# Output projection in three float32r passes instead of fp32 matmuls, in a fused attention and feed-forward block

## The diff under test

`wo` is loaded into `wo_raw`. ScalarE copies it, two heads at a time, to a float32r tile `wo_hi`, and GpSimd subtracts that from the raw weights to get `wo_lo`. The output of the attention, which ScalarE copied from its PSUM bank to `oT`, is copied to a float32r `oT_hi`, and VectorE subtracts it from the bank to get `oT_lo`. The projection then has three float32r matmuls for each head. The bank of the attention output is free for the next unit once `oT_lo` is made. The order of the instructions of all engines is another one, in the prologue, the loop bodies and the tail; the key transposes of groups 2 and 3 and the feed-forward parts take other places in the steps, and `k_row` shares its memory with other tiles.

```diff
+        wo_raw = sb("wo_raw", [P, 2, WOC, C])
+        wo_hi = sb("wo_hi", [P, 2, WOC, C], F32R)
+        wo_lo = sb("wo_lo", [P, 2, WOC, C], F32R)
...
             def load_wo(k):
                 if k >= 2:
-                    sp.wait_ge(wo_done, WOC // 2 * (k - 1))
+                    sp.wait_ge(wo_lo_done, RT * (k - 1))
...
             def weighted_values(n):
-                    pe.wait_ge(oT_done, n)
+                    pe.wait_ge(oT_lo_done, n)
...
             def out_proj(n):
-                pe.wait_ge(wo_in[k % 2], 16 * (k // 2 + 1))
-                pe.wait_ge(oT_done, n + 1)
+                pe.wait_ge(wo_hi_done, RT * (k + 1))
+                pe.wait_ge(wo_lo_done, RT * (k + 1))
+                pe.wait_ge(oT_hi_done, n + 1)
+                pe.wait_ge(oT_lo_done, n + 1)
...
                 for h in range(HU):
-                    mm = pe.matmul(bank_y[:, c * C:(c + 1) * C], oT[:, n % 2, h], wo_sb[:, k % 2, h],
-                                   start=(n == 0 and h == 0), stop=(n >= NP - RT and h == HU - 1), skip_group_check=True)
+                    y, first, last = bank_y[:, c * C:(c + 1) * C], n == 0 and h == 0, n >= NP - RT and h == HU - 1
+                    pe.matmul(y, oT_hi[:, n % 2, h], wo_hi[:, k % 2, h], start=first, stop=False, skip_group_check=True)
+                    pe.matmul(y, oT_hi[:, n % 2, h], wo_lo[:, k % 2, h], start=False, stop=False, skip_group_check=True)
+                    mm = pe.matmul(y, oT_lo[:, n % 2, h], wo_hi[:, k % 2, h], start=False, stop=last, skip_group_check=True)
...
             def body(t):                                   # TensorE
                 scores(t + 1, 3)
                 scores(t + 1, 2)
+                scores(t + 1, 0)
                 transposes(t, 0)
-                scores(t + 1, 0)
+                q_transposes(t + 2)
                 transposes(t, 1)
-                q_transposes(t + 2)
                 weighted_values(t - 1)
                 scores(t + 1, 1)
+                q_proj(t + 4)
+                transposes(t, 2)
                 part(middle.get(t))
                 out_proj(t - 2)
-                transposes(t, 2)
-                q_proj(t + 4)
                 part(end.get(t))
...
+            def oT_low(n):                                 # VectorE, last in each step
+                dve.wait_ge(oT_hi_done, n + 1)
+                dst, hi = (t[:, n % 2].rearrange("p h (i r) -> p h i r", r=G) for t in (oT_lo, oT_hi))
+                src = bank_o[:].rearrange("p (i h r) -> p h i r", h=HU, r=G)
+                dve.tensor_tensor(dst, src, hi.bitcast(F32), ALU.subtract).then_inc(oT_lo_done, 1)
...
+            def wo_high(k, part):                          # ScalarE
+                act.wait_ge(wo_in[k % 2], 16 * (k // 2 + 1))
+                if k >= 2:
+                    act.wait_ge(wo_done, RT * (k - 1))
+                h = slice(2 * part, 2 * part + 2)
+                act.activation(wo_hi[:, k % 2, h], wo_raw[:, k % 2, h], ACT.Copy).then_inc(wo_hi_done, 1)
...
+            x_copy(0)                                      # ScalarE, prologue
             x_own(1)
-            x_copy(0)
             x_own(0)
...
+            def wo_low(k, part):                           # GpSimd
+                pool.wait_ge(wo_hi_done, RT * k + part + 1)
+                h = slice(2 * part, 2 * part + 2)
+                pool.tensor_tensor(wo_lo[:, k % 2, h], wo_raw[:, k % 2, h], wo_hi[:, k % 2, h].bitcast(F32),
+                                   ALU.subtract).then_inc(wo_lo_done, 1)
...
             def body(t):                                   # GpSimd
                 q_add(t + 3)
                 normalise(t + 1, 3)
+                normalise(t + 1, 0)
+                normalise(t + 1, 2)
...
                 normalise(t + 1, 1)
+                wo_low(t // 2, t % 2)
+                if (t + 6) // 2 < NQ:
+                    wq_low((t + 6) // 2, (t + 6) % 2)
                 if t in wf_at:
                     wf_add(wf_at[t])
...
+                q_power(t + 4)
```

More of the change, by code:

```diff
@@ L74, in build @@
     wf_at = {i + 1: i for i in range(NWF)}
-    middle = {9: ("U", 0), 10: ("G", 1), 11: ("U", 2), 12: ("G", 3), 15: ("D", 0)}
-    end = {3: ("T", 2), 7: ("T", 3), 9: ("G", 0), 10: ("U", 1), 11: ("G", 2), 12: ("U", 3)}
+    middle = {3: ("T", 2), 7: ("T", 3), 9: ("U", 0), 10: ("G", 1), 11: ("G", 2), 12: ("U", 3), 15: ("D", 0)}
+    end = {9: ("G", 0), 10: ("U", 1), 11: ("U", 2), 12: ("G", 3)}
     keys_at = {1: 2, 5: 3}
@@ L112, in build @@
         wq_lo = sb("wq_lo", [P, 2, CC, W4], F32R)
-        wo_sb = sb("wo_sb", [P, 2, WOC, C])
+        wo_raw = sb("wo_raw", [P, 2, WOC, C])
+        wo_hi = sb("wo_hi", [P, 2, WOC, C], F32R)
+        wo_lo = sb("wo_lo", [P, 2, WOC, C], F32R)
         wf_raw = sb("wf_raw", [P, WFR, 512])
@@ L131, in build @@
         pT = sb("pT", [P, 2, 15, P])
-        oT = sb("oT", [P, 2, HU, P])
+        oT_hi = sb("oT_hi", [P, 2, HU, P], F32R)
+        oT_lo = sb("oT_lo", [P, 2, HU, P], F32R)
         given = sb("given", [P, 9 * D + G2])
@@ L160, in build @@
         k_square = sb("k_square", [P, NB, D], BF16)
-        k_row = sb("k_row", [P, 3, NB, D])
         k_a = sb("k_a", [P, NB, D])
@@ L170, in build @@
             x_sb = sb_early("x_sb", [P, NB, C])
+            k_row = sb_early("k_row", [P, 3, NB, D])
         gate_t = sb("gate_t", [P, 2, 512])
@@ L223, in build @@
         pT_ready, pT_done = sems("pT_ready", 3), sems("pT_done", 3)
-        out_ready, oT_done, wo_done = sem("out_ready"), sem("oT_done"), sem("wo_done")
+        out_ready, oT_hi_done, oT_lo_done, wo_done = sem("out_ready"), sem("oT_hi_done"), sem("oT_lo_done"), sem("wo_done")
+        wo_hi_done, wo_lo_done = sem("wo_hi_done"), sem("wo_lo_done")
         gate_ready, up_ready, gate_done, up_done = sem("gate_ready"), sem("up_ready"), sem("gate_done"), sem("up_done")
@@ L300, in load_wo @@
                 if k >= 2:
-                    sp.wait_ge(wo_done, WOC // 2 * (k - 1))
-                sp.dma_start(wo_sb[:, k % 2], wo[:, k * WOC:(k + 1) * WOC]).then_inc(wo_in[k % 2], 16)
+                    sp.wait_ge(wo_lo_done, RT * (k - 1))
+                sp.dma_start(wo_raw[:, k % 2], wo[:, k * WOC:(k + 1) * WOC]).then_inc(wo_in[k % 2], 16)
             def load_wf(i):
@@ L338, in _ @@
             sp.dma_start(wk_sb[:, 1:KV], wk[:, 1:KV]).then_inc(wk_in[1], 16)
+            load_wf(0)
+            load_wo(0)
             load_wq(1)
-            load_wo(0)
-            load_wf(0)
             load_wf(1)
@@ L344, in _ @@
             load_wq(2)
+            spread_scales(1)
             load_own()
-            spread_scales(1)
+            load_wf(3)
             load_wf(2)
@@ L350, in _ @@
             load_wo(1)
-            load_wf(3)
             spread_scales(3)
@@ L601, in _ @@
             k_proj(0)
+            q_proj(0)
             v_proj(0)
-            q_proj(0)
             q_proj(1)
@@ L614, in _ @@
             scores(0, 1)
+            q_proj(2)
             k_proj(2)
-            q_proj(2)
             scores(1, 3)
             scores(1, 2)
+            k_transposes(1)
             q_proj(3)
             scores(1, 0)
-            k_transposes(1)
             v_proj(3)
@@ L647, in late_body @@
                 scores(t + 1, 3)
-                transposes(t, 0)
                 q_transposes(t + 2)
-                part(middle.get(t))
                 scores(t + 1, 2)
                 scores(t + 1, 0)
+                transposes(t, 0)
+                transposes(t, 1)
+                part(middle.get(t))
                 part(end.get(t))
-                transposes(t, 1)
                 weighted_values(t - 1)
@@ L670, in _ @@
             transposes(n, 2)
-            out_proj(n - 1)
             ffn_down(1)
             weighted_values(n)
+            out_proj(n - 1)
             out_proj(n)
@@ L868, in act_second @@
                                       ALU.subtract).then_inc(act_done, 1)
+            def oT_low(n):
+                if not 0 <= n < NP:
+                    return
+                dve.wait_ge(oT_hi_done, n + 1)
+                dst, hi = (t[:, n % 2].rearrange("p h (i r) -> p h i r", r=G) for t in (oT_lo, oT_hi))
+                src = bank_o[:].rearrange("p (i h r) -> p h i r", h=HU, r=G)
+                dve.tensor_tensor(dst, src, hi.bitcast(F32), ALU.subtract).then_inc(oT_lo_done, 1)
             def add_ffn(c):
@@ L892, in _ @@
             dve.wait_ge(eps_made, 2)
+            k_mean_square(0)
             query_tables()
-            k_mean_square(0)
             k_rotate(0)
@@ L898, in _ @@
             q_rotate(0)
+            q_mean_square(1)
             first_q_add()
-            q_mean_square(1)
             kt_low(0)
-            mask_copy()
             q_low(0)
             q_rotate(1)
+            mask_copy()
             k_mean_square(1)
@@ L910, in _ @@
             masked_min(0, 1)
+            k_rotate(1)
             q_low(1)
-            k_rotate(1)
             inverse(0, 0)
```

(125 more changed lines are left out.)

## What the kernel has to compute

```python
q, k, v = xn @ Wq, xn @ Wk, xn @ Wv              # 32, 4 and 4 heads of 128
q, k = rope(rms_norm(q)), rope(rms_norm(k))
attn = softmax(where(causal, q @ k.T * 128 ** -0.5, min))
out = (attn @ v).reshape(b, s, 32 * 128) @ Wo    # 4096 -> 256: the output projection
g, u = qdot(xn, w_gating[0]), qdot(xn, w_gating[1])     # e4m3 operands
return x + out + qdot(gelu(g) * u, w_linear)
```

## Where the time went without the edit

| | |
|---|---|
| time, median of 3 runs | 190.72 us (184.99 to 207.6) |
| the profiled execution, its own time | 184.47 us |
| its span on the slowest core (others 178.3 and up) | 182.5 us |
| TensorE matmuls busy | 170.0 us (93%) |
| VectorE busy | 124.2 us (68%) |
| ScalarE busy | 122.9 us (67%) |
| GpSimd busy | 118.7 us (65%) |
| output projection, 128 matmul instructions | 30.2 us, 380 ns each |

### One profiled run, no edit

The page is one execution under the profiler, slowest core; times in us unless marked ns, Lnnn a source line. Parts: engine busy times, 40 slices in busy tenths (PEclk is TensorE's granted clock), DMA queues, the critical chain, the costliest instruction groups (busy, mean ns, idle before and its releaser), DMA issues.

```text
span 182.5 us, 3526 instructions; the slowest of 8 cores (178.3 to 182.5 us)
## 1 busy us (share of the span) xinstructions
PE 170.0 (93%) x961; PEld 137.8 (76%) x961; DVE 124.2 (68%) x364; ACT 122.9 (67%) x438; POOL 118.7 (65%) x142
## 2 busy tenths in 40 slices
PE   7759979997968999999999999999999999999984
PEld 2359679896747888788888787978787878778852
DVE  1861946655277988875789939774759999888120
ACT  2032693949689758789886877777869699764420
POOL 1302265379579979989795998988596887940000
PEclk9956999999999999999999999999999999999999
DMA  4999006063435114433434251522400400030000
GB/s 126 201 291 307 16 2 172 7 137 36 64 113 103 13 8 61 114 58 115 69 110 96 80 176 14 161 58 49 128 2 0 115 0 4 2 115 4 0 29 29
DMA packets 17618, 14.54 MB, mean 80 GB/s; under 512 B 12224, under 2 KB 13632, under 8 KB 17600
## 3 DMA queue, kind: packets, MB, share of 16 engines
q1 hardware_dynamic: 17168, 13.93, 31.7%
q10 hardware_dynamic: 432, 0.39, 1.1%
HBM read 14.02 MB, written 0.29 MB: 78 GB/s over the span
## 4 chain that ended last, share of the span: by engine, by line
PE 63%; DVE 11%; DMA 8%; ACT 5%; issue 5%; POOL 5%; SPq 1%; DVEq 0%; ACTq 0%
PE bank_o L535 15%; PE bank_y L550 11%; PE bank_t L518 7%; DMA rstd_bounce<-q_rstd 4%; PE bank_s L372 3%; PE bank_s L374 3%; PE bank_s L373 3%; PE bank_m L465 3%; PE bank_t L430 2%; PE bank_q L374 2%; PE bank_q L372 2%; PE bank_q L373 2%; DMA x_sb<-in_x 2%; PE bank_t L408 2%; DMA q_scale<-rstd_bounce 2%
## 5 line engine op out<-in xcount | busy, mean ns | idle before, releaser
L1060 ACT ACTIVATE probs<-probs,exp_bias 128x448 f32<-128x448 f32 (+5 forms) x64 | 34.2, 541 | 15.2 <-DVE exp_bias L808 15.1
L808 DVE CUSTOM_DVE_ANT_0 probs<-bank_s,maskf,q_scale 128x448 f32<-128x448 f32 (+3 forms) x64 | 31.4, 511 | 16.1 <-DMA q_scale<-rstd_bounce 9.1
L1250 POOL TENSOR_SCALAR probs<-probs,inv_sum 128x64 f32<-128x64 f32 (+7 forms) x60 | 33.8, 578 | 7.2 <-DVE inv_sum L820 7.2
L535 PE MATMUL bank_o<-pT,v_sb 128*128 128x512 f32 (+3 forms) x128 | 37.2, 434 | 0.0
L535 PEld LDWEIGHTS bank_o<-pT,v_sb 128*128 128x128 f32 x128 | 23.1, 190 | 12.8 <-issue 7.6
L550 PE MATMUL bank_y<-wo_sb,oT 128*128 128x256 f32 x128 | 30.2, 380 | 0.7 <-issue 0.7
L1072 ACT ACTIVATE pT<-bank_t 128x512 f32<-128x512 f32 (+1 forms) x48 | 25.1, 525 | 6.1 <-PE bank_t L518 5.9
L518 PE MATMUL bank_t<-given,probs 128*128 128x128 f32 x160 | 25.3, 274 | 1.1 <-POOL probs L1250 0.8
L550 PEld LDWEIGHTS bank_y<-wo_sb,oT 128*128 128x128 f32 x128 | 23.2, 190 | 3.5 <-issue 0.9
L518 PEld LDWEIGHTS bank_t<-given,probs 128*128 128x128 f32 x160 | 19.5, 143 | 3.5 <-ACT pT L1072 0.7
L1237 POOL TENSOR_TENSOR q_rstd<-q_meansq,neg_half 128x4 f32<-128x4 f32 x16 | 16.5, 1029 | 6.7 <-DVE q_meansq L783 6.7
(11 more groups left out here) (129 smaller groups left out, 351.2 us busy)
## 6 DMA issues: line engine op xcount, KB each, us to landing
wq_raw<-in_wq SPq DMA_DIRECT2D x8, 512.0 KB, 6.9
wo_sb<-in_wo SPq DMA_DIRECT2D x8, 512.0 KB, 4.8
wf_raw<-in_wf SPq DMA_DIRECT2D x12, 256.0 KB, 4.1
q_scale<-rstd_bounce SPq DMA_DIRECT2D x64, 0.5 KB, 2.1
wv_sb<-in_wv SPq DMA_DIRECT2D x1, 512.0 KB, 10.6
given<-in_tables SPq DMA_DIRECT2D x1, 384.0 KB, 6.7
wk_sb<-in_wk SPq DMA_DIRECT2D x1, 384.0 KB, 11.1
x_sb<-in_x ACTq DMA_DIRECT2D x2, 128.0 KB, 3.3
```

Of the source, the lines that this page charges most:

```text
L535: mm = pe.matmul(bank_o[:, j * P:NB * P], v_sb[:, j, g], p_keys(r, j), start=(j == 0), stop=(j == NB - 1))
L808: dve.tensor_tensor_reduce(probs[:, r, cols(n, i)], bank_s[i % 2][:, part_of_bank(n, i)], maskf[:, S - w:S], scale=q_scale[:, n % NS, i:i ...
L1060: act.activation(p, p, ACT.Exp, bias=exp_bias[:, n % 2, column(i)], scale=-1.0, accum_out=row_sum[:, n % 2, column(i)]).then_inc(exp_done[ ...
L1250: pool.tensor_scalar(p, p, inv_sum[:, n % 2, column(i)], 1.0, ALU.mult, ALU.mult).then_inc(probs_ready[i], 1)
```

## A guess before measuring

TensorE was taken to bound 60 to 150 us, GpSimd taking over in early steps. From 184.5 us, 1.7 us kept and up to 1 us at the start, against some 2 us for queues, gave about 184 us, range 179 to 190.5.

## On the chip

The kernel now needs 2.4% more time.

The kernel became slower: 189.94 us median of four runs (188.51 to 192.24), 1.024 of the kernel before with a 95% interval of 1.013 to 1.035. Its profiled execution took 190.22 us, against 184.47 us before. The medians include executions in which one die ran at a lower clock, and the ratio leaves those out: it compares three executions (188.51 to 190.22 us) with two of the kernel before (184.98 and 184.99 us).

The account below looks back on a forecast made before the run.

Parts of the forecast that it names:

- TensorE gains 0.29 us per unit of heads: Output projection, 60 to 150 us: 1.44 us instead of 1.73 us per pair, 4.6 us in all if TensorE stays the limit.
- GpSimd becomes the limit: First nine or so steps: 1.29 us more per 8.55 us makes GpSimd need 15.5 and 16.6 of every 15 us.
- at the old pace, so that nothing is collected in the first nine steps: First nine or so steps: the 0.29 us are not collected; some six later pairs keep their gain, 1.7 us.
- Tighter queues cost some 2 us: Engine queues, place not named: being tighter, they cost some 2 us.
- The earlier copy of the transposed input gives up to 1 us: Start of the kernel: copying the transposed input earlier may give up to 1 us.
- The way to the other side, 190 us by a full GpSimd: GpSimd, full from 60 to 120 us, delays normalised tiles; with new 0.5 us waits in nine steps, 190 us.

## Review

### Why the prediction was wrong

The main cause of the loss is the work that makes the operands of the three passes, on engines that had little room, and not the matmuls or the new order. The new order with fp32 matmuls ran at 0.993 of the kernel before, and with the passes at 1.024. With GpSimd's new subtraction cut to a few columns and the loads of `wo` moved to a free queue a step earlier, the passes ran at 0.998; each of the two edits alone left 1.016. So the late load and GpSimd's subtraction are two limits that have to go together; that either edit alone helps is not shown, as both intervals (1.010 to 1.021 and 1.006 to 1.026) overlap that of the changed kernel, 1.013 to 1.035. TensorE's saving shows in no total: at 0.998 (0.994 to 1.002) the passes are still not faster than fp32 in the same order, 0.993 (0.989 to 0.998).

- **TensorE gains 0.29 us per unit of heads: right.** Twelve float32r matmuls of 256 columns took 1.44 us, eight fp32 ones 1.73 us. Steps (from one unit's product with the values to the next unit's) with nothing else in the way fell from 8.4 to 8.1 us.
- **GpSimd becomes the limit: right; at the old pace, so that nothing is collected in the first nine steps: wrong.** The forecast added 1.29 us to a busy share and got 15.5 to 16.6 of 15 us. With the load early, one round of GpSimd's list was 8.13 us in the chain, no more than the 8.1 us that the step took with GpSimd relieved. Plain steps kept their gain. The loss came in the steps with extra work, where VectorE's or GpSimd's list had no room: between units 5 and 6 (counted from 0) it was 0.8 us, between 11 and 12 it was 3.3 us.
- **Tighter queues cost some 2 us: this term was far too small, and the step that failed.** With both the late load and GpSimd's subtraction taken away the ratio fell by 2.6%, from 1.024 to 0.998; that is some 4.8 us, an estimate from 185 us. Two new waits were in the term that the forecast did not name. The first is the load of `wo`: ScalarE now needs it more than a step earlier, in an in-order list, and stood 1.1 to 10.2 us for it per core, most on cores that ended late. With the load early as the only edit the ratio was still 1.016; with GpSimd's subtraction cut as well it was 0.998. The second is VectorE's list in the step from unit 11 to 12, 7.9 us before, 9.0 us by the order alone, 11.2 us in the changed kernel. There VectorE was idle for only 0.17 us: it had 0.67 us more to do for the new subtraction, for which the next product waits, and one of its own instructions took 1.77 us in place of 0.68 us beside GpSimd's addition.
- **The earlier copy of the transposed input gives up to 1 us: given back.** On the median core the first product with the values started 2.4 us earlier (47.7 to 45.3 us), and the second unit came 2.4 us later after it (7.2 to 9.6 us). How much of either is due to that copy was not tested.
- **The way to the other side, 190 us by a full GpSimd: the time came out there, 189.94 us,** but by luck as far as the mechanism goes: it took GpSimd together with the late load. GpSimd's subtraction with the load early makes 1.016.

The chances leaned to no change, with 0.28 on slower. The range, 179 to 190.5 us, holds the median, but the direction and the size of the loss were missed.

What stays open is VectorE's share. In the step from unit 11 to 12 its list took 11.2 us in the changed kernel, 10.65 us with GpSimd's subtraction cut, 10.3 us with its own cut as well, and 10.1 us in the new order with fp32 matmuls. So cutting GpSimd's work also relieved VectorE, and the runs do not part the two. When VectorE's new subtraction was cut on top of both edits, the ratio went from 0.998 (0.994 to 1.002) to 0.990 (0.980 to 1.000), and the step was still 0.5 to 1.0 us above that of the new order with fp32 matmuls.

### What to carry to other kernels

A saving on the busiest engine is worth only what its feeders can follow: sum one round of each engine's list with the new instructions in it, step by step, and look hardest at the steps that already carry extra work. When a copy or a cast is put between a load and its user, the load is needed earlier, and by another engine; if that engine runs in order and does urgent work too, the load must be issued that much earlier, from a queue that does not stand behind something slow. When two limits lie close together, taking one away shows little, so test them together too.

### What the runs showed that was not expected

A wait on ScalarE also cost clock. On core 0 of the changed kernel ScalarE waited for `wo`, and one step took 14.9 us, where the median core's took 9.6 us. In it TensorE was busy 2.32 of 4 us, and in the next 4 us the mean granted clock was 0.53, so that most of it ran at the lower level of 1.2 GHz. The query projection's matmuls then followed each other every 0.43 us, where they take 0.23 us at full clock. Windows of 4 us of that core:

```profile
116.00:120.00 4.00, 2.32 (x11) 1.48 (x9) 0.47 (x2) 2.69 (x12) 1.97 (x2) 1.00 0.06 0
120.00:124.00 4.00, 3.05 (x8) 2.37 (x9) 4.00 (x11) 3.50 (x13) 4.00 (x4) 0.53 0.29 70
```

GpSimd's work also made VectorE's own instructions longer. On core 1 of the changed kernel, the same 128x128 instruction took 0.35 us and then 1.38 us, and the long one ended just after GpSimd's addition, which ran from 93.51 to 94.98 us (timeline: start us, us, engine, line, operation):

```profile
93.22 0.35 DVE L750 SCALAR_TENSOR_TENSOR k_a<-k_row,k_rstd,ck 128x128 f32<-128x128 f32 x1
...
93.51 1.47 POOL L1277 TENSOR_TENSOR rope_a<-rope_a,rope_b 128x512 f32<-128x512 f32 x1
93.74 1.38 DVE L750 SCALAR_TENSOR_TENSOR k_a<-k_row,k_rstd,ck 128x128 f32<-128x128 f32 x1
...
96.99 0.67 DVE L884 TENSOR_TENSOR oT_lo<-bank_o,oT_hi 128x512 fp32r<-128x512 f32 x1
...
97.80 1.42 PE L539 MATMUL bank_o<-pT,v_sb 128*128 128x512 f32 x3 [0.38 <-DVE oT_lo L884]
```

The Trainium skill, page "SBUF — State Buffer", section "Who interferes with whom", says that VectorE and GpSimd contend for one shared pair of ports under an exclusive lock. The trace agrees with it, with 1.38 us in place of 0.35 us. Over the whole kernel the mean of this instruction was 388 ns on core 1 before, 451 ns in the new order with fp32 matmuls and 537 ns after, so a part comes with the order. The rows also show what hangs on it: VectorE comes late to `oT_lo`, and TensorE waits for the bank.
